# An early-fusion block: fused columns by kind, values turned two elements at a time, keys' turns written packed, a new order of the stage, filler transposes

### Which function is being tuned?

```python
h = concat([patches(x) @ W.T + b + pos_emb, txt], axis=1)      # (128, 48, 256)
x = layernorm(h) @ W_qkv + b_qkv
x = x.reshape(Bv, HEADS, Sv, -1)
q, k, v = split(x, 3, axis=-1)
attn = softmax(q @ k.T * (2 * HIDDEN) ** -0.5 + causal_mask)
h = h + (attn @ v).reshape(Bv, Sv, -1) @ W_out + b_out
xn = layernorm(layernorm(h), 1e-3) * ln_gamma + ln_beta
gamma = max(abs(xn))                                            # over everything
w_q = clip(round(w / (mean(abs(w)) + EPS)), -1, 1)
h = h + clip(xn * QB / gamma, -QB + EPS, QB - EPS) @ w_q * (gamma * beta / QB)
```

### What does the change do?

- The columns of the fused weights and biases are reordered on the way in: 256 of q, 256 of k, 256 of v, and those of v by element first. The projection's two products per row group are 512 and 256 columns wide in place of 384 and 384. q and k go to one tile, v to a tile padded to 64 positions per element.
- v is turned two elements at a time: 8 transposes of 128 columns per stage in two groups, in place of 16 of 48 columns in four. ScalarE still issues 8 copies per stage.
- The 32x32 turns of the keys are written packed ((s g) in place of (g s)), and the score matmuls read the keys with a step of 32 words.
- The lists of all engines are reordered. q and k are split once the 512 columns are there.
- The first loads of weights and patches are halved; the fused weights, the biases and the output weights come by ScalarE's queue; scaling of biases moves behind the first normalization.
- Transposes of the identity that nothing reads (pe_keep) are put at waits of TensorE in the head and the tail.

```diff
+COLUMNS = (slice(0, 2 * E), slice(2 * E, 3 * E))
...
-        qkv = sb("qkv", [P, R, QKV])
+        qk = sb("qk", [P, R, 2 * E])
+        vE = sb("vE", [P, D, SP2])
...
+        def pe_keep(n):
+            for _ in range(n):
+                nc.tensor.transpose(psP[:, 0, :], ident[:], ident[:])
...
 pe_iteration, the new order:
+            if cur:
+                pe_scores(pe, s, par, 0, prev)
+            if s >= 2:
+                pe_turn_norm(pe, s - 2, 0)
...
+            if prev:
+                pe_turn(pe, s - 1, 1 - par, 7)
+            if nxt:
+                pe_norm(pe, s + 1, 1 - par, 0, emb)
+                pe_norm(pe, s + 1, 1 - par, 1, emb)
+            if prev:
+                pe_values(pe, s - 1, 1 - par, 6)
+                pe_values(pe, s - 1, 1 - par, 7)
+            if s >= 2:
+                pe_turn_norm(pe, s - 2, 1)
+            if s == ST:
+                pe_keep(40)
+            if cur:
+                pe_scores(pe, s, par, 1, prev)
+            if nxt:
+                pe_project(pe, s + 1, 1 - par, 0, 0)
+            if cur:
+                pe_turn(pe, s, par, 0)
+            if nxt:
+                pe_project(pe, s + 1, 1 - par, 0, 1)
+            if cur:
+                pe_turn(pe, s, par, 1)
+            if nxt:
+                pe_project(pe, s + 1, 1 - par, 1, 0)
+            if prev:
+                pe_turn_outputs(pe, s - 1, 0)
+            if cur:
+                pe_values(pe, s, par, 0)
+                pe_values(pe, s, par, 1)
+            if prev:
+                pe_turn_outputs(pe, s - 1, 1)
+            if cur:
+                pe_scores(pe, s, par, 2, prev)
+            if nxt:
+                pe_project(pe, s + 1, 1 - par, 1, 1)
...
+            if prev:
+                pe_project_out(pe, s - 1, 0)
+            if cur:
+                pe_turn(pe, s, par, 2)
+            if nxt:
+                pe_project(pe, s + 1, 1 - par, 2, 0)
+            if cur:
+                pe_scores(pe, s, par, 3, prev)
+                pe_values(pe, s, par, 2)
+            if nxt:
+                pe_project(pe, s + 1, 1 - par, 2, 1)
+            if cur:
+                pe_turn(pe, s, par, 3)
+            if nxt:
+                pe_turn_values(pe, s + 1, 1 - par, 0)
+            if prev:
+                pe_project_out(pe, s - 1, 1)
+            if cur:
+                pe_turn(pe, s, par, 4)
+                pe_values(pe, s, par, 3)
+            if nxt:
+                pe_turn_values(pe, s + 1, 1 - par, 1)
+            if cur:
+                pe_turn(pe, s, par, 5)
+                pe_values(pe, s, par, 4)
+                pe_values(pe, s, par, 5)
+                pe_turn(pe, s, par, 6)
...
 pe_head:
+            pe.wait_ge(wq_max, 1)
+            pe_rows(pe, "weights")
+            pe_columns(pe, "weights")
+            pe_keep(8)
             pe_embed(pe, 1, 1, 0)
             pe_embed(pe, 1, 1, 1)
+            pe_keep(8)
             pe_norm(pe, 0, 0, 0, True)
...
 pe_end:
+            pe_keep(40)
             pe_turn_norm(pe, ST - 1, 0)
             pe_turn_norm(pe, ST - 1, 1)
...
 pe_scores:
-                                                  kT16[par][rows, g * S:(g + 1) * S, 1 - low],
+                                                  kT16[par].rearrange("p (s g) w -> p g s w", g=32)[rows, g, :, 1 - low],
...
 pe_turn_values:
-            rows = qkv[:].rearrange("p r (j c) -> p (r j) c", c=S)
-            for q in range(2 * part, 2 * part + 2):
-                A_free(pe, s, 9 + q)
-                for i in range(4):
-                    mm = nc.tensor.transpose(A_bank(par, 9 + q)[0:S, i * P:(i + 1) * P], rows[:, :, 2 * D + 4 * q + i],
-                                             ident[:])
-                mm.then_inc(v_mm, 1)
+            A_free(pe, s, 9 + part)
+            for i in range(4):
+                e = 8 * part + 2 * i
+                mm = nc.tensor.transpose(A_bank(par, 9 + part)[:, i * P:(i + 1) * P],
+                                         vE[:, e:e + 2, :].rearrange("p e s -> p (e s)"), ident[:])
+            mm.then_inc(v_mm, 1)
...
 act_high:
-            act.wait_ge(q_ev, after(s, 6, 2 * r + 2))
+            act.wait_ge(q_ev, after(s, 6, 2 * r + 1))
...
 act_values:
-            for q in range(2 * part, 2 * part + 2):
-                act.wait_ge(v_mm, after(s, 4, q + 1))
-                src = A_bank(par, 9 + q)[0:S, :].rearrange("p (e v u w) -> p u v w e", e=4, v=2, u=2)
+            act.wait_ge(v_mm, after(s, 2, part + 1))
+            for x in range(2):
+                src = A_bank(par, 9 + part)[64 * x:64 * x + S, :].rearrange("p (e v u w) -> p u v w e", e=4, v=2, u=2)
                 for hu in range(2):
-                    dst = vT[par][64 * hu:64 * hu + S, :, 32 * hu + 4 * q:32 * hu + 4 * q + 4].rearrange("p (v w) e -> p v w e", v=2)
-                    a = nc.scalar.activation(dst, src[:, hu], ACT.Copy)
-                a.then_inc(v_ev, 1)
+                    e = 32 * hu + 8 * part + x
+                    dst = vT[par][64 * hu:64 * hu + S, :, e:e + 7:2]
+                    a = nc.scalar.activation(dst.rearrange("p (v w) e -> p v w e", v=2), src[:, hu], ACT.Copy)
+            a.then_inc(v_ev, 1)
...
 dve_project:
-            nc.vector.tensor_tensor(qkv[:, r, ch * 384:(ch + 1) * 384], A_bank(par, 3 + 2 * r + ch)[:, 0:384],
-                                    bq_sb[:, ch * 384:(ch + 1) * 384], ALU.add).then_inc(q_ev, 1)
+            cols = COLUMNS[ch]
+            out, bank, bias = qk[:, r, :], A_bank(par, 3 + 2 * r + ch)[:, 0:cols.stop - cols.start], bq_sb[:, cols]
+            if ch == 1:
+                out = vE[:, :, r * J:(r + 1) * J]
+                bank, bias = (x.rearrange("p (e j) -> p e j", e=D) for x in (bank, bias))
+            nc.vector.tensor_tensor(out, bank, bias, ALU.add).then_inc(q_ev, 1)
...
 dve_turn:
-            for dst, src, n in ((qT[par], qp[r % 2], J // 2), (kT[par], kp[r % 2], J)):
-                view = dst[:].rearrange("p (g s) -> p s g", g=32)[:, r * n:(r + 1) * n, :]
-                nc.vector.transpose(view, src[:]).then_inc(qk_t, 1)
+            view = qT[par][:].rearrange("p (g s) -> p s g", g=32)[:, r * J // 2:(r + 1) * J // 2, :]
+            nc.vector.transpose(view, qp[r % 2][:]).then_inc(qk_t, 1)
+            view = kT[par][:].rearrange("p (s g) -> p s g", g=32)[:, r * J:(r + 1) * J, :]
+            nc.vector.transpose(view, kp[r % 2][:]).then_inc(qk_t, 1)
...
 dve_head:
             dve_norm1(dve, 0)
+            dve_biases(dve)
             dve_embed(dve, 1, 1)
...
+        def dve_biases(dve):
+            for g in range(3):
+                nc.vector.tensor_scalar(bq_parts[:, g, :], bq_parts[:, g, :], wq_scale[:, g:g + 1], None,
+                                        ALU.mult).then_inc(wq_sc, 1)
+            dve.wait_ge(s_one, ONES)
+            for b in range(2):
+                for hu in range(2):
+                    ones = vT[b][64 * hu:64 * hu + 64, :, 32 * hu + D]
+                    nc.vector.tensor_scalar(ones, ones, wq_scale[64 * hu:64 * hu + 64, 2:3], None, ALU.mult).then_inc(wq_sc, 1)
...
 after the loop, TensorE:
+                pe_keep(16)
                 pe.wait_ge(g_max, 1)
                 pe_rows(pe, "gamma")
+                pe_keep(5)
                 pe_columns(pe, "gamma")
+                pe_keep(10)
```

More of the change, by code:

```diff
@@ L131, in build @@
         wq_scale = small[:, 45:48]
-        wq_parts = wq_in.rearrange("p (a g d) -> p a g d", g=3, d=D)
-        wq16_parts = wq16[:].rearrange("p w k (a g d) -> p w (k a) g d", g=3, d=D)
+        wq_parts = wq_in.rearrange("p (k g n) -> p k g n", k=KT, g=3)
+        wq16_parts = wq16[:].rearrange("p w k (g n) -> p w k g n", g=3)
+        bq_parts = bq_sb[:].rearrange("p (g n) -> p g n", g=3)
         pairs = [ctx.enter_context(nc.psum_tensor(n, [P, 2, 512], F32)) for n in ("psS", "psO", "psPC", "psA")]
@@ L171, in build @@
         st_o = [sem(f"st_o{i}") for i in range(2)]
-        ONES = 20
+        ONES = 21
+        W_MAX = 1
         def after(s, per, k):
@@ L234, in dve_across @@
             if op == ALU.max:
-                a = nc.vector.tensor_scalar(spread[0:n, :], turned[0:n, :], small[0:n, 20:21], None, ALU.max)
+                a = nc.vector.tensor_scalar(rows_of[which][0:n, :], turned[0:n, :], small[0:n, 20:21], None, ALU.max)
             else:
-                a = nc.vector.tensor_scalar(spread[0:n, :], turned[0:n, :], 0.0, small[0:n, 20:21], ALU.mult, ALU.add)
+                a = nc.vector.tensor_scalar(rows_of[which][0:n, :], turned[0:n, :], 0.0, small[0:n, 20:21], ALU.mult, ALU.add)
             a.then_inc(row_all, 1)
@@ L257, in pe_iteration @@
                 pe_turn_norm(pe, s - 2, 0)
+            if s == 0:
+                pe.wait_ge(s_abs, 1)
+                pe_rows(pe, "mean")
             if prev:
@@ L291, in pe_iteration @@
                 pe_project(pe, s + 1, 1 - par, 1, 1)
+            if s == 0:
+                pe_columns(pe, "mean")
             if prev:
                 pe_project_out(pe, s - 1, 0)
```

(160 more changed lines are left out.)

57 lines of the change are left out of this document (14 added, 43 removed).

### What does the profiler show before the change?

The page is one execution under the profiler, slowest core; times in us unless marked ns, Lnnn a source line. Parts: engine busy times, 40 slices in busy tenths (PEclk is TensorE's granted clock), DMA queues, the critical chain, the costliest instruction groups (busy, mean ns, idle before and its releaser), DMA issues.

```text
span 564.3 us, 19367 instructions
## 1 busy us (share of the span) xinstructions
PE 482.4 (85%) x8358; PEld 365.8 (65%) x8358; DVE 466.1 (83%) x818; ACT 332.3 (59%) x605; POOL 249.8 (44%) x249
## 2 busy tenths in 40 slices
PE   3456889999999999999999999999999796844897
PEld 2234576767776777776767677777777574633675
DVE  7757689898989898989898989898989896724797
ACT  0024375858585858585858585858585958542121
POOL 0014465646465555555555555555555554300000
PEclk9668899999999999999999999999999999856799
DMA  8210101010101010110011010111000000000154
GB/s 255 79 57 5 55 12 49 16 45 11 50 21 40 13 47 21 40 28 33 20 42 26 35 26 34 29 34 29 3 12 3 3 2 2 2 2 1 59 198 190
DMA packets 11829, 23.00 MB, mean 41 GB/s; under 512 B 2144, under 2 KB 5856, under 8 KB 11744
## 3 DMA queue, kind: packets, MB, share of 16 engines
q1 hardware_dynamic: 11744, 21.77, 11.9%
HBM read 13.37 MB, written 6.29 MB: 35 GB/s over the span
## 4 chain that ended last, share of the span: by engine, by line
PE 64%; ACT 16%; issue 11%; DVE 7%; POOL 1%; DMA 0%; SPq 0%; POOLq 0%; ACTq 0%; DVEq 0%
PE psA L421 15%; PE psPC L369 9%; PE psO L384 8%; PE psA L396 7%; PE psPC L462 7%; ACT vT L584 5%; PE psS L357 4%; ACT PT L567 3%; ACT OT L595 2%; PE psS L1135 2%; ACT Pr L573 2%; PE psPC L450 2%; ACT kp L553 2%; PE psPC L1135 2%; PE psA L407 2%
## 5 line engine op out<-in xcount | busy, mean ns | idle before, releaser
L657 POOL TENSOR_TENSOR Pr<-Sm,mx 128x768 f32<-128x768 f32 x64 | 94.4, 1476 | 193.8 <-DVE mx L776 193.8
L421 PE MATMUL psA<-wq,hT 128*128 128x384 f16 x576 | 111.1, 332 | 2.7 <-DVE hT L790 2.7
L567 ACT ACTIVATE PT<-psPC 128x384 f32<-128x384 f32 x128 | 62.9, 492 | 61.2 <-PE psPC L369 60.5
L369 PE MATMUL psPC<-ident,Pr 128*128 128x128 f32 x512 | 82.6, 285 | 8.7 <-ACT Pr L573 5.0
L421 PEld LDWEIGHTS psA<-wq,hT 128*128 128x128 f16 x576 | 54.5, 99 | 37.5 <-DVE hT L790 3.3
L573 ACT ACTIVATE Pr<-Pr 128x768 f32<-128x768 f32 x64 | 53.9, 842 | 33.1 <-POOL Pr L657 33.0
L369 PEld LDWEIGHTS psPC<-ident,Pr 128*128 128x128 f32 x512 | 56.5, 142 | 23.6 <-ACT Pr L573 11.7
L772 DVE SCALAR_TENSOR_TENSOR Sm<-psS,small,mask 128x768 f32<-128x768 f32 x64 | 64.8, 1012 | 7.6 <-PE psS L357 4.9
L384 PEld LDWEIGHTS psO<-PT,vT 128*49 128x49 f32 x2048 | 54.7, 127 | 20.0 <-issue 10.6
L384 PE MATMUL psO<-PT,vT 128*49 128x48 f32 x2048 | 65.0, 214 | 0.9 <-ACT PT L567 0.8
L396 PE MATMUL psA<-XNT 128*128 128x256 f32 x192 | 51.3, 422 | 14.8 <-DVE small L991 7.5
(11 more groups left out here) (105 smaller groups left out, 752.7 us busy)
## 6 DMA issues: line engine op xcount, KB each, us to landing
XNT<-x_patches SPq DMA_DIRECT2D x16, 384.0 KB, 3.9
out<-H SPq DMA_DIRECT2D x16, 384.0 KB, 2.3
H<-txt_whole SPq DMA_DIRECT2D x16, 240.0 KB
H<-emb SPq DMA_DIRECT2D x32, 40.0 KB
XNT<-tok_w SPq DMA_DIRECT2D x1, 768.0 KB, 5.4
O<-w_qkv SPq DMA_DIRECT2D x1, 768.0 KB, 7.7
H<-emb SPq DMA_DIRECT2D x16, 48.0 KB
bq_sb<-b_qkv SPq DMA_DIRECT2D x1, 384.0 KB, 7.8
```

The lines of the kernel that those rows point to most:

```text
L369: mm = nc.tensor.transpose(psP[:, k, :], Pr[un // 2 % 2][:, 8 * (un % 2) + 2 * k:8 * (un % 2) + 2 * k + 2, :].rearrange("p a b -> p (a b)" ...
L421: mm = nc.tensor.matmul(A_bank(par, 3 + 2 * r + ch)[:, 0:384], hT16[:, hw, k, r * P:(r + 1) * P], wq16[:, ww, k, ch * 384:(ch + 1) * 384], ...
L567: nc.scalar.activation(PT[un % 2][:].rearrange("p k (v s) -> p k v s", v=2), psP.rearrange("p k (v s) -> p k v s", v=2)[:, :, :, 0:S], ACT ...
L657: nc.gpsimd.tensor_tensor(dst, src, top, ALU.subtract).then_inc(s_sub, 1)
```

### How fast was the old version?

| What | Value |
|---|---|
| Median of 3 runs (lowest to highest) | 566.33 us (565.64 to 566.56) |
| The profiled execution, its span | 566.17 us, 564.3 us |
| Busy over the span: PE, DVE, ACT, POOL | 85%, 83%, 59%, 44% |
| 250 to 282 us: PE, DVE, ACT, POOL busy | 30.44, 28.00, 23.19, 17.00 us |
| Granted clock, 0 to 50 us; 50 to 80 us | 0.79; 0.90 |
| Granted clock, 472 to 500; 520 to 540; 540 to 564 us | 0.87; 0.74; 1.00 |
| 32x32 turn of the outputs, 1536 elements, written packed | 1778 ns |
| Scaling of biases and of the ones, before the first normalization | 29.99 to 32.02 us |
| Chain that ended last: PE, ACT, issue, DVE | 64%, 16%, 11%, 7% |

### What was predicted before the run?

The prediction took TensorE to bound the kernel in the repeated stage. It summed 31 us from the stages plus 8 us from head and tail, minus 8 us for score reads, to 31 us gained: 535 us, between 515 and 555 us.

### Did it help?

New time over old: 1.0273, so slower.

The changed kernel is slower: 582.07 us median (578.67 to 583.52, 4 runs) against 566.16 us (565.64 to 566.56, 4 runs), a ratio of 1.0273 with a 95% interval of 1.0223 to 1.0323. The forecast was 535 us, between 515 and 555 us. The profiled execution took 580.85 us, its span 578.1 us against 564.3 us.

A forecast was written before the change was run, and what follows sets the result against it.

The forecast's parts named there:

- a quarter to a half dearer: Score matmuls, repeated stage: moving reads 128 bytes apart might bring back 10 to 20 us on TensorE's path; 8 us counted.
- the strongest way to end slower: Score matmuls: wide-step reads double their cost, 44 us more, gains stay near 35 us, giving 575 us; chance of slower 0.07.
- Turning the values two elements at a time, with new order: Repeated stage: fewer value transposes and waits on TensorE save about 2.1 us a stage, 31 us over 15 stages.
- The packed turn of the keys frees VectorE: Repeated stage: key turn falls from 1098 towards 650 ns, giving VectorE 1.3 us a stage; nothing counted for it.
- Moving the scaling of the biases, and fillers, give 4 us in the head: Head: scaling (about 2 us) leaves the way to the first normalization, fillers keep the clock up: about 4 us.
- Fillers in the waits of the tail give 4 us: Tail, granted clock 0.59: filler transposes in TensorE's waits may give 4 us, though forty can also hold up real work.

### Why was the prediction wrong?

The main cause of the measured slowdown is the step with which the score matmuls read the keys. It had been forecast that reading them 128 bytes apart would make these 4096 matmuls a quarter to a half dearer, 10 to 20 us, and only 8 us, less than the low end of that, were put in the sum. They became 2.2 times as long: 44.3 us before, 96.0 us after, a batch of 64 from 0.68 to 1.50 us. With the keys' layout alone put back, the changed kernel took 538.83 us in place of 582.07; with that layout alone put in the kernel before, it took 601.09 us in place of 565.87. This is the step that failed: the mechanism was in the forecast, but its size was not, 8 us where 43 us were measured. It was in truth the case named as the strongest way to end slower (a doubled cost, 44 us more, 575 us), and it got 7 chances in 100. Nothing in the profile before bore out "a quarter to a half": no matmul there read a moving operand with such a step, so the price was open, and a price that is open on a group of 44.3 us on the bounding engine has to widen the range and the chances. An unknown factor of 1.25 to 1.5 and one of 2 stood on equally thin ground.

The second miss is smaller. Without the price of the reads the forecast's gains were 31 us in the stages and 8 us in head and tail, 39 us; with the keys' layout put back the kernel gained 566.16 - 538.83 = 27 us. So of the 47 us between 535 and 582 us, 35 are the price of the keys' layout beyond the 8 us, and 12 are gains that did not come. That 538.83 us is so near the forecast's 535 us is luck: that kernel does not pay for the reads, and the 8 us put in for them made up for most of the missing 12. The stages gave 21.0 us there and the tail 6.3 us, and the head lost 0.5 us.

Point by point, the other terms:

- *Turning the values two elements at a time, with new order, would save 2.1 us a stage, 31 us in all.* The direction held, the size was too large. With the keys' layout put back, the stage went from 28.16 to 26.87 us, 1.29 us less. Halving the turns took 37.5 - 20.8 = 16.7 us of TensorE's time, 1.04 us a stage, as forecast. The waits of 1.2 us a stage before the third and fourth group of turns went away. But a wait for ScalarE's copy of the outputs came in before the value products: 12.5 us in 16 waits, 0.8 us a stage. TensorE's idle time in a stage thus only fell from about 1.5 to 1.4 us. The wait that was taken out was followed by another one.
- *The packed turn of the keys frees VectorE, but this gives no time.* The turn fell from 1098 to 728 ns (650 was forecast), 1.1 us a stage. In the changed kernel VectorE was busy for 24.4 of 29.64 us and waited 25.7 us in all for the scores, 4.9 us before, so nothing can be seen of it. With the layout back, VectorE is busy for 25.0 of 26.87 us, and there some of it may be of use: with keys 8 bytes apart (545.64 us, one execution) the score batches are 0.84 us a stage longer, and the stage only 0.36 us. How much of that difference is the shorter turn's, and how much is longer batches that fill waits of TensorE, no run separates.
- *Moving the scaling of the biases, and fillers, give 4 us in the head.* It gave none: the first score batch starts at 54.22 us, before at 54.11 us. The scaling of the biases did leave the way to the first normalization, but it stands in VectorE's list ahead of what the embedding needs next, and the second half of the first transposes waited 2.3 us for that embedding. The mean granted clock of the first 50 us rose only from 0.79 to 0.83, and the 36 projection products took 7.95 us, 7.53 before.
- *Fillers in the waits of the tail give 4 us.* It gave 6.9 us: 4.1 between the last score batch and the first product of the final phase, 2.8 behind it. The granted clock shows how. In the first of these stretches TensorE was busy for 16.92 of 35.38 us before, at a mean granted clock of 0.65; with fillers and the new order it was busy for 26.62 of 31.31 us at 1.00. Before, eight output products behind a wait of 4 us took 3.78 us, and the first 12 products of the final phase 5.46 us; afterwards they took 1.99 and 2.83 us. How much of the 4.1 us is the fillers' and how much the new order's was not tried by a run of its own.

The sum of the changed kernel closes in the spans: 20.6 us more between the first and the last score batch, 0.1 us in the head, 6.9 us less in the tail, 13.8 us in all, from 564.3 to 578.1 us. In the kernel with the layout put back the same stretch is 21.0 us shorter than before.

### What carries over to other kernels?

A layout that is cheaper to write can be dearer to read, and the two ends are on different engines: price both, in the unit of the engine that bounds the stage. Here an engine with slack saved 0.37 us on each of three writes a stage, and the engine without slack paid 0.82 us on each of four batches. When a change rests on a price that no row shows, measure that access alone first, or give the bad case the chance that ignorance deserves.

### What did the runs show of the hardware that was not expected?

- The rate of small f16 matmuls (48 moving columns, four row groups side by side) hangs on the step of the moving operand: 0.68 us for 64 at 4 bytes, 0.89 at 8, 1.56 at 16, 1.50 at 128. The Trainium skill, "SBUF — State Buffer", in the note on cachelines in the section "Door 1: The DMA port swizzle", says that reads within one line of 16 bytes go at full bandwidth when a line gets at least two, and that each access to a new line pays. The trace agrees that reads which change the line each time pay: the batch is 2.3 times as long at 16 bytes, and no longer than that at 128. It does not agree with the same note's 8 bf16 elements as the distance that one can stride for free, if that holds for fp16: 8 such elements are 16 bytes, and cost 2.3 times as much here. Two reads a line (8 bytes) were not free either, at 1.3 times.
- VectorE's 32x32 turn of 512 words took 1096 ns when it wrote single words apart, and 731 ns with runs of two words, as fast as packed (728 ns).
- 16 bytes was slightly slower than 128 bytes (99.8 against 96.0 us). No run here tells why.
- The four times of the changed kernel spread by 0.8% and follow the granted clock of the run: 578.67 us at 0.975, 580.85 at 0.970, 583.52 and 583.28 at 0.961. The profiled run of the kernel before stood at 0.946, so the average clock alone says nothing of which kernel is faster.
